# A graph-attention and expert-FFN kernel: token lists by one-hot products on PE, token rows gathered in the expert stage, one-hots of pass two on ACT alone

## Chip, cores and metric

The kernel runs on one core of a Trainium2 chip. The metric is device time in microseconds (us) of one execution, lower is better. A profiled execution gives the trace; its span is measured from the first to the last instruction.

## What is computed

The reference normalizes 6250 token rows of 256 numbers, runs one graph-attention layer over 100,000 edges (8 heads, scores per edge, a softmax over the edges of each destination, a weighted sum of value rows), a feed-forward block of width 1024, and then a layer of 8 experts. This last part is where most of the change lies:

```
gate_scores = x @ Wg + bg                      # x: layernorm of the rows so far, [6250, 256]
_, idx = jax.lax.top_k(gate_scores, 2)         # two experts of the eight for every token
mask = one_hot(idx, 8).sum(axis=-2)
h = gelu(einsum('td,edh->teh', x, W1) + b1)    # each expert: 256 -> 512 -> 256
y = einsum('teh,ehd->ted', h, W2) + b2
out = x_before + einsum('ted,te->td', y, mask) # the two experts' rows are added to the token's row
```

The other part that is touched is the weighted sum over edges: `out[dst] += attn * v[src]`, with the edges sorted by `dst`.

## The kernel before, in words

Everything is 128 rows high. The 6250 tokens are 49 windows of 128 (TOKEN_WINDOWS), padded to 50 (WINDOWS). The program is a row of phases, each a block in which the five engines run their own streams and meet at the end; semaphores order them inside. The phases are setup, node (q, k, v), scores (pass one over the edges), softmax, gather (pass two), attention output, FFN, routing, experts.

**Softmax** (`softmax_phase`, from L721). Beside its own work, SP writes a table `slots_table` in HBM full of zero rows, each with the number of a spare output row behind it (L763 to L767).

**Pass two** (`gather_phase`, from L871). 248 groups of four steps (UNIT = 4) are taken in 62 laps of four (RING = 4). For each group SP loads 4 x 128 value rows. POOL subtracts keys (`place`, L933) and copies the softmax weights beside the rows (L937). ACT makes three of the four 128 x 128 one-hot matrices: three ACTIVATE of |iota - place| into `far` (L913), then one Relu over all three (L918). DVE makes the fourth with one compare (`pick`, L953), multiplies the rows with the weights (`weigh`, L946) and adds the finished sum of the group before into the accumulator (`add`, L961). PE multiplies the one-hots with the rows (L994, four fp32 matmuls a group, each two records in the trace). DVE's order in a lap is pick and weigh for group j + 1, then add for group j; at the head of each lap it loads the four window numbers.

**Routing** (`route_phase`, from L1298). A gating loop goes over 25 pairs of windows: ACT normalizes two windows into `xn` (L1389, two buffers), PE transposes and multiplies with the gate weights, DVE copies. SP meanwhile issues the expert weights (two of 4 MB, two short ones) and the output's first value, `out<-r` (L1343 to L1351). Then a chain on DVE finds the two experts of each token and gives each of the 98 columns of 128 token choices its row in the slot table (`place`, L1491). A second loop sends the rows out: ACT normalizes each window once more with its token number behind it (L1401 to L1404), and POOL writes it with two indirect DMAs, one for each choice (L1370), 98 in all. The slot table is so sorted by expert, in 56 pairs of 128-row tiles (PAIRS); the second loop ends the phase.

**Experts** (`expert_phase`, from L1539). SP loads a pair of tiles from the slot table, four buffers ahead (L1569). PE transposes it (L1656), multiplies up (L1666) and down (L1677); ACT applies Gelu; DVE copies the transposed rows (L1606), copies the expert's up weights (L1607) and adds the bias (L1613). POOL adds the result into `out` with two indirect, accumulating DMAs a pair (L1588), waits until they have landed, and only then frees the buffer.

Of the kernel before, what the change touches and what calls it, by code (L numbers as in the profile page):

```python
# [20 lines left out]
P = 128  # L21
# [20 lines left out]
OUT_WINDOWS = TOKEN_WINDOWS + 2  # L42
PAIRS = (2 * TOKEN_WINDOWS * P + EXPERTS * (2 * P - 1)) // (2 * P)
# [404 lines left out]
UNIT = 4  # L448
# [272 lines left out]
def softmax_phase(nc, g, a):  # L721
# [3 lines left out]
    with ExitStack() as ctx:  # L725
# [10 lines left out]
        zeros = t.sb("zeros", [P, 2, D + 1])  # L736
        tps = [t.ps(f"mx_ps{u}", [P, 512]) for u in range(2)]
        row_ps = t.ps("row_ps", [P, 512])
        zeroed, slots_cleared = t.sem("mx_zeroed"), t.sem("mx_cleared")
# [11 lines left out]

        @block.gpsimd
        def _(pool):
            nc.gpsimd.memset(zeros[:, :, 0:D], 0.0).then_inc(zeroed, 1)

            for s in range(2):
                nc.gpsimd.iota(zeros[:, s, D:D + 1].bitcast(i32), [[0, 1]], base=(TOKEN_WINDOWS + s) * P,
                               channel_multiplier=1).then_inc(zeroed, 1)

        @block.sync  # L760
        def _(sp):

            sp.wait_ge(zeroed, 3)  # L763
            for s in range(2):
                sp.dma_start(a.slots_d.rearrange("(n s p) d -> p n s d", s=2, p=P)[:, :, s, :],
                             bcast(zeros[:, s:s + 1, :], [P, PAIRS, D + 1])).then_inc(slots_cleared, 16)
            sp.wait_ge(slots_cleared, 32)  # L767
# [103 lines left out]
def gather_phase(nc, g, a):  # L871
# [3 lines left out]
    with ExitStack() as ctx:  # L875
# [3 lines left out]
        BY_ACT = UNIT - 1  # L879
        far = t.sb("far_v", [P, 2, BY_ACT, P], bf16)  # L880
# [6 lines left out]
        far_ready, picked = t.sem("ag_far"), t.sem("ag_picked")  # L887
# [18 lines left out]
        def _(act):  # L906
            act.wait_ge(cleared, 2)
            with act.Fori(0, LAPS) as i:
                for r in range(RING):
                    j = i * RING + r  # L910
                    act.wait_ge(placed, j + 1)
                    for s in range(BY_ACT):
                        nc.scalar.activation(far[:, r % 2, s, :], g.iota_row[:], ACT.Abs, bias=place[:, r, s:s + 1],  # L913
                                             scale=-1.0).then_inc(far_ready, 1)

                    act.wait_ge(summed, j + 1)
                    act.wait_ge(far_ready, (j + 1 + RING) * BY_ACT)
                    nc.scalar.activation(onehot[:, r, 0:BY_ACT, :], far[:, r % 2, :, :], ACT.Relu,  # L918
                                         bias=one_p[:], scale=-1.0).then_inc(selected, 1)

        @block.gpsimd
        def _(pool):
            nc.gpsimd.memset(one_p[:], 1.0).then_inc(cleared, 1)
            pool.sem_inc(far_ready, RING * BY_ACT)
            pool.sem_inc(picked, RING)
            with pool.Fori(0, LAPS) as i:
                for r in range(RING):
                    j = i * RING + r
                    base = base_of(mybir.EngineType.Pool, j)

                    pool.wait_ge(far_ready, (j + 1) * BY_ACT)
                    pool.wait_ge(picked, j + 1)
# [7 lines left out]
        def _(dve):  # L940
# [8 lines left out]
            def pick(j, r):  # L949

                dve.wait_ge(placed, j + 1)
                dve.wait_ge(summed, j + 1)
                nc.vector.tensor_scalar(onehot[:, r % RING, BY_ACT, :], g.iota_row[:], place[:, r % RING, BY_ACT:UNIT], None,  # L953
                                        ALU.is_equal).then_inc(picked, 1)

# [19 lines left out]
            pick(0, 0)  # L975
# [7 lines left out]
        def _(pe):  # L983
            pe.sem_inc(summed, RING)
            with pe.Fori(0, LAPS) as i:
                for r in range(RING):
                    j = i * RING + r
                    pe.wait_ge(selected, j + 1)
                    pe.wait_ge(picked, j + 1 + RING)
# [308 lines left out]
def route_phase(nc, g, a):  # L1298
# [6 lines left out]
    RING = 4  # L1305
    with ExitStack() as ctx:
        t = Tools(nc, ctx)
        wg, bg = t.sb("wg", [P, KC, EXPERTS]), t.sb("bg", [P, EXPERTS])
        xn = t.sb("xn_r", [P, 2, 2, D])
# [14 lines left out]
        rows = t.sb("rows_r", [P, RING, D + 1])  # L1324
        tokens = t.sb("tokens", [P, W], i32)
        stage = t.sb("stage_r", [P, RING, 2], i32)
        tp = [t.ps(f"tp_r{u}", [P, 512]) for u in range(2)]
        gate_ps = [t.ps(f"gate_ps{u}", [P, 512]) for u in range(2)]
        count_ps = [t.ps(f"count_ps{n}", [P, 512]) for n in range(4)]
        w_in, weights_in, y_out = t.sem("rt_w_in"), t.sem("rt_weights_in"), t.sem("rt_y_out")  # L1330
# [3 lines left out]
        placed, row_ready = t.sem("rt_placed"), t.sem("rt_row")  # L1334
        sent = [t.sem(f"rt_sent{r}") for r in range(RING)]
        block = ctx.enter_context(nc.Block())

        @block.sync
        def _(sp):
# [10 lines left out]

            sp.dma_start(a.out.rearrange("(w p) d -> p w d", p=P), g.acc[:, 0:OUT_WINDOWS, 0:D]).then_inc(y_out, 16)  # L1351
            sp.wait_ge(weights_in, 64)
# [3 lines left out]
        def _(pool):  # L1356
# [3 lines left out]
            nc.gpsimd.iota(tokens[:], [[P, W]], base=0, channel_multiplier=1).then_inc(consts, 1)  # L1360
            pool.wait_ge(placed, 1)

            def send(w, r):


                pool.wait_ge(row_ready, w + 1)

                pool.sem_inc(g.carried, 1)
                for k in range(2):
                    nc.gpsimd.indirect_dma_start(  # L1370
                        out=a.slots_d, out_offset=bass.IndirectOffsetOnAxis(ap=stage[:, r, k:k + 1], axis=0),
                        in_=rows[:, r, :], in_offset=None).then_inc(sent[r], 16)

            with pool.Fori(0, W // RING) as i:
                for r in range(RING):
                    send(i * RING + r, r)
            for w in range(W // RING * RING, W):
                send(w, w % RING)
            for r in range(RING):
                pool.wait_ge(sent[r], 32 * len(range(r, W, RING)))  # L1380

        @block.scalar
        def _(act):
            def norm_pair(n, u):

                act.wait_ge(turned, n + 1)
                for s in range(2):
# [417 lines left out]
```

## Time and profile before

| | us |
|---|---|
| runs of the kernel before | 3107.79, 3113.05, 3104.19 |
| median | 3107.79 |
| the profiled execution's own time | 3098.65 |
| its span (first to last instruction) | 3096.4 |

The profiled execution is 9.1 us under the median of the runs. By stages, in us from the span's start: scores until 1267, softmax until 1383, pass two until 1938, attention output and FFN until 2418, the gating loop until 2484, the chain on DVE until 2509, the sending loop until 2645, the experts until the end. Busy times of a stage show which engine fills it; the timeline shows what an engine waited for (in brackets: idle time before the instruction and what ended it). The profile's DMA part gives each transfer's size and the time from issue to landing. "PEclk" is the clock that TensorE was granted, 1.00 being 2.4 GHz and 0.50 being 1.2 GHz.

### The profile page before, as it was taken

The page shows a single profiled execution, that of the slowest core. Times are in us where ns is not written, and L with a number is a line of the kernel's source. Part 1 is how long each engine was busy: PE and PEld are TensorE (multiplying, and loading weights), DVE is VectorE, ACT ScalarE, POOL GpSimd, SP SyncE. Part 2 cuts the span into 40 slices and gives each one's busy share as a digit, 9 for nine tenths or more (in the row PEclk, how much of TensorE's full clock was granted, in tenths as well). Part 3 has the DMA queues.
Part 4 walks back from the last instruction along what each step waited for, and adds up shares of the span by engine and source line. Part 5 has one row for each costly group of instructions (what it writes and reads, how often), then busy time and mean ns, then how long its engine had stood idle before and what let it go on. Part 6 is the DMA issues. An engine that isn't in the chain of part 4 may idle for free. (4 is left out here: it accounts for less than half of the span.)

```text
span 3096.4 us, 47642 instructions
## 1 busy us (share of the span) xinstructions
PE 2389.5 (77%) x9803; PEld 1824.4 (59%) x9804; DVE 1756.4 (57%) x2491; ACT 1116.6 (36%) x2450; POOL 1330.3 (43%) x1579
## 2 busy tenths in 40 slices
PE   2997777777777778318888888899999810799997
PEld 1655555554555555216666666568888810688886
DVE  6657667766667767888888888443333330122221
ACT  0223232323223323007777776333333412233332
POOL 2017777777777777104444444000000047244444
PEclk9998778788877777659999999999999655899999
DMA  5239999999999999926777877310000612244443
GB/s 135 95 120 345 341 342 343 338 341 342 340 342 343 339 341 343 255 59 205 243 243 242 242 242 235 92 36 17 17 20 17 212 58 104 55 69 68 71 69 54
DMA packets 479178, 597.13 MB, mean 193 GB/s; under 512 B 51539, under 2 KB 413094, under 8 KB 479032
## 3 DMA queue, kind: packets, MB, share of 16 engines
q0 software_dynamic: 87952, 247.12, 26.5%
q1 hardware_dynamic: 281249, 240.73, 26.3%
q10 hardware_dynamic: 109959, 109.07, 10.1%
q8 instruction: 8, 0.13, 0.0%
q14 instruction: 10, 0.08, 0.0%
HBM read 425.10 MB, written 171.66 MB: 193 GB/s over the span
## 5 line engine op out<-in xcount | busy, mean ns | idle before, releaser
L559 POOL DMA_INDIRECT x_or_keys<-kv_table,k_stage x832 | 787.2, 946 | 254.9 <-issue 228.2
L695 PE MATMUL q_ps<-r,onehotT 128*128 x1664 | 573.5, 506 | 98.7 <-ACT onehotT L627 98.3
L994 PE MATMUL sum_ps<-v_rows,onehot_v 128*128 128x264 f32 x1984 | 473.0, 392 | 81.8 <-issue 64.3
L695 PEld LDWEIGHTS q_ps<-r,onehotT 128*128 128x128 f32 x1664 | 400.6, 252 | 183.1 <-issue 114.8
L994 PEld LDWEIGHTS sum_ps<-v_rows,onehot_v 128*128 128x128 f32 x1984 | 363.4, 191 | 191.2 <-issue 112.8
L578 DVE TENSOR_TENSOR x_or_keys<-x_or_keys,ep_ps 128x1024 f32<-128x1024 f32 x208 | 253.5, 1219 | 250.3 <-DMA x_or_keys<-kv_table,k_stage 246.6
L1588 POOL DMA_INDIRECT out<-res_m,x_m x112 | 189.7, 1694 | 262.6 <-DVE res_m L1613 237.7
L946 DVE TENSOR_TENSOR v_rows<-v_rows 128x1024 f32<-128x1024 f32 x248 | 301.8, 1217 | 0.0
L633 ACT COPY k_stage<-src 128x4 int32 x204 | 39.4, 193 | 703.4 <-DVE x_or_keys L578 696.5
L585 DVE TENSOR_TENSOR x_or_keys<-x_or_keys,q_ps 128x1024 f32<-128x1024 f32 x208 | 252.6, 1215 | 67.7 <-PE q_ps L695 65.8
L913 ACT ACTIVATE far_v<-iota_row,place_v 128x128 bf16<-128x128 f32 x744 | 243.5, 390 | 107.7 <-POOL place_v L933 77.2
L679 PE MATMUL ep_ps<-we,ef 128*128 128x64 f32 x832 | 156.6, 318 | 148.7 <-DVE x_or_keys L578 132.2
L679 PEld LDWEIGHTS ep_ps<-we,ef 128*128 128x128 f32 x832 | 128.1, 221 | 212.1 <-issue 193.6
L590 DVE TENSOR_REDUCE scores<-x_or_keys 128x1024 f32 (+1 forms) x208 | 252.1, 1212 | 0.0
L1606 DVE COPY xT_m<-tp_m 128x512 f32<-128x512 f32 x56 | 38.7, 692 | 318.6 <-PE tp_m L1656 318.6
L933 POOL TENSOR_TENSOR place_v<-rel,first_key 128x4 f32 x248 | 165.0, 665 | 119.8 <-DVE onehot_v L953 57.3
L1357 POOL IOTA iota_p_r<- 128x1 f32 x1 | 0.1, 136 | 489.1 <-POOLq L1162 489.1
L1677 PE MATMUL y_ps_m<-expert_w,hT_m 128*128 x896 | 205.4, 383 | 3.7 <-issue 0.9
L1666 PE MATMUL h_ps_m<-xT_m,w_now 128*128 128x256 f32 x896 | 205.2, 383 | 2.9 <-DVE w_now L1607 2.9
L1666 PEld LDWEIGHTS h_ps_m<-xT_m,w_now 128*128 128x128 f32 x896 | 172.3, 193 | 26.8 <-DVE w_now L1607 1.8
L1677 PEld LDWEIGHTS y_ps_m<-expert_w,hT_m 128*128 128x128 f32 x896 | 166.3, 190 | 30.0 <-issue 9.7
L1275 PE MATMUL h_ps<-xT_f,w_f 128*128 128x256 f32 x800 | 178.9, 383 | 1.2 <-DVE xT_f L1210 1.2
(259 smaller groups left out, 3142.9 us busy)
## 6 DMA issues: line engine op xcount, KB each, us to landing
v_rows<-v_by_step SPq DMA_DIRECT2D x248, 512.0 KB, 4.3
v_by_step<-x_or_keys ACTq DMA_DIRECT2D x208, 512.0 KB
ef<-in_ef_t SPq DMA_DIRECT2D x832, 32.0 KB
slots_table<-zeros SPq DMA_DIRECT2D x2, 7196.0 KB, 45.6
x_m<-slots_table SPq DMA_DIRECT2D x56, 257.0 KB, 2.7
x_or_keys<-kv_table,k_stage POOLq DMA_INDIRECT x832
kv_table<-x_or_keys SPq DMA_DIRECT2D x50, 256.0 KB, 2.0
expert_w<-in_E SPq DMA_DIRECT2D x2, 4096.0 KB, 19.8
```

The costliest lines, as they stand in the source:

```text
L559: nc.gpsimd.indirect_dma_start(out=k[:, p, s, :], out_offset=None, in_=a.kv_d, in_offset=bass.IndirectOffsetOnAxis(ap=stage[:, p, s:s + 1] ...
L578: nc.vector.tensor_tensor(rows, rows, bcast(ep, [P, UNIT, HEADS, DH]), ALU.add).then_inc(ep_used, 1)
L585: nc.vector.tensor_tensor(rows, rows, q_ps[slot % 2][:].rearrange("p (s c) -> p s c", s=UNIT), ALU.mult).then_inc(q_used, 1)
L590: nc.vector.tensor_reduce(out=g.scores[:, bass.ds(n * UNIT, UNIT), :], in_=k[:, slot % BODY, :, 0:D].rearrange("p s (h d) -> p s h d", d=D ...
L679: last = nc.tensor.matmul(ep_ps[slot % 2][:, s * 2 * DH:(s + 1) * 2 * DH], ef[:, slot % BODY, s, :], we[:], start=True, stop=True)
L695: last = nc.tensor.matmul(q_ps[p % 2][:, s * D:(s + 1) * D], onehotT[:, p % 2, s, :], g.q[:, bass.ds(win, 1), :].rearrange("p o d -> p (o ...
L913: nc.scalar.activation(far[:, r % 2, s, :], g.iota_row[:], ACT.Abs, bias=place[:, r, s:s + 1], scale=-1.0).then_inc(far_ready, 1)
L946: nc.vector.tensor_tensor(rows, rows, bcast(v[:, r % RING, :, D:ACC][:, :, :, None], [P, UNIT, HEADS, DH]), ALU.mult).then_inc(weighted, 1)
L994: last = nc.tensor.matmul(sum_ps[r][:, 0:ACC], onehot[:, r, s, :], v[:, r, s, :], start=(s == 0), stop=(s == UNIT - 1))
L1588: nc.gpsimd.indirect_dma_start(out=a.out, out_offset=bass.IndirectOffsetOnAxis(ap=x[:, r, s, D:D + 1].bitcast(i32), axis=0), in_=res[:, r ...
L1666: last = nc.tensor.matmul(h_ps[f][:, 0:2 * P], w1[:, u, c * EH + f * P:c * EH + (f + 1) * P], xT[:, u, c, :], start=(c == 0), stop=(c == K ...
L1677: last = nc.tensor.matmul(y_ps[u][:, s * D:(s + 1) * D], hT[:, u, f, s * P:(s + 1) * P], g.w2[:, bass.ds(expert, 1), f, :].rearrange("p o ...
```

## The change

1. **The slot table is gone.** The softmax phase no longer clears it, and the routing phase no longer sends rows into it. Instead SP stores each pair of normalized windows to an HBM table `xn_table` as the gating loop makes it (25 stores of 256 KB, four buffers `xn`, ACT waits until the buffer's earlier store has landed), and one window of zeros for padding.
2. **Token lists by products.** From the row number of each token choice, DVE makes in seven sets of 14 columns a one-hot of the tile (128 x 1568 numbers a set, one instruction) and, for each column, a one-hot of the lane times the token's number (128 x 128). PE sums the 98 products into one 128 x 112 matrix: entry (lane, tile) is the token of that slot, plus one. Three instructions turn empty slots into spare rows.
3. **The expert stage gathers.** POOL fetches the 2 x 128 token rows of a pair with two indirect DMAs from `xn_table`, three pairs ahead of the accumulating ones; SP has no work there. POOL waits for the landing of the adds of pair n only ahead of those of pair n + 1.
4. **Pass two:** ACT makes all four one-hots (four ACTIVATE, Relu over 512 columns); DVE's `pick` is gone.

```
 gather_phase
-                    for s in range(BY_ACT):
+                    for s in range(UNIT):
                         nc.scalar.activation(far[:, r % 2, s, :], g.iota_row[:], ACT.Abs, bias=place[:, r, s:s + 1],
                                              scale=-1.0).then_inc(far_ready, 1)
...
-                    nc.scalar.activation(onehot[:, r, 0:BY_ACT, :], far[:, r % 2, :, :], ACT.Relu,
+                    nc.scalar.activation(onehot[:, r, :, :], far[:, r % 2, :, :], ACT.Relu,
                                          bias=one_p[:], scale=-1.0).then_inc(selected, 1)
...
-                        pick(j + 1, r + 1)
                         weigh(i, j + 1, r + 1)
                     add(j, r, wins[r])
 route_phase, SP (behind out<-r)
+            sp.dma_start(xn_w[:, WINDOWS, :], zeros[:]).then_inc(zeros_out, 16)
+            def store(n, r):
+                sp.wait_ge(xn_ready, n + 1)
+                sp.dma_start(xn_w[:, bass.ds(n * 2, 2), :], xn[:, r, :, :]).then_inc(xn_out[r], 16)
 route_phase, ACT
+            def norm_pair(n, r, trip):
                 act.wait_ge(turned, n + 1)
+                act.wait_ge(xn_out[r], trip * 16 + 16)
...
+            for r in range(XR):
+                act.sem_inc(xn_out[r], 16)
 route_phase, DVE
-            nc.vector.tensor_copy(g.place[:], place[:]).then_inc(placed, 1)
+            for n in range(SETS):
+                if n >= 2:
+                    dve.wait_ge(tokens_sum, n - 1)
+                cols = slice(n * SET, (n + 1) * SET)
+                nc.vector.tensor_tensor(in_tile[:, n % 2, :, :], bcast(g.iota_row[:, None, 0:TILES], [P, SET, TILES]),
+                                        bcast(tile_f[:, cols][:, :, None], [P, SET, TILES]), ALU.is_equal).then_inc(hot_tile, 1)
+                for k in range(SET):
+                    nc.vector.tensor_scalar(in_lane[:, n % 2, k, :], g.iota_row[:], lane_f[:, col], token[:, col],
+                                            ALU.is_equal, ALU.mult).then_inc(hot_lane, 1)
 route_phase, PE
+            for n in range(SETS):
+                pe.wait_ge(hot_tile, n + 1)
+                for k in range(SET):
+                    pe.wait_ge(hot_lane, n * SET + k + 1)
+                    last = nc.tensor.matmul(token_ps[:, 0:TILES], in_lane[:, n % 2, k, :], in_tile[:, n % 2, k, :],
+                                            start=(n + k == 0), stop=(n == SETS - 1 and k == SET - 1))
+                last.then_inc(tokens_sum, 1)
 expert_phase, POOL
+            def gather(n):
+                if n >= RING:
+                    pool.wait_ge(turned, n - RING + 1)
+                for s in range(2):
+                    tile = 2 * n + s
+                    nc.gpsimd.indirect_dma_start(
+                        out=x[:, r, s, :], out_offset=None, in_=a.xn_d,
+                        in_offset=bass.IndirectOffsetOnAxis(ap=g.token_of[:, tile:tile + 1], axis=0)).then_inc(x_in[r], 16)
+            def add(n):
+                if n >= 1:
+                    pool.wait_ge(added, n * 32)
+                    pool.sem_inc(left, 1)
+                pool.wait_ge(res_ready, n + 3)
+                for s in range(2):
+                    tile = 2 * n + s
+                    nc.gpsimd.indirect_dma_start(
+                        out=a.out, out_offset=bass.IndirectOffsetOnAxis(ap=g.token_of[:, tile:tile + 1], axis=0),
+                        in_=res[:, n % 2, s, :], in_offset=None, compute_op=ALU.add).then_inc(added, 16)
+            for n in range(PAIRS):
+                if n + RING - 1 <= LAST:
+                    gather(n + RING - 1)
+                add(n)
```

The order of instructions shows three places. First DVE in pass two, the head of a lap, before (group_row holds the window numbers, r is the accumulator, v_rows the value rows):

```order
L476 TENSOR_LOAD group_row
L951 REGISTER_ALU
L953 TENSOR_SCALAR onehot_v<-iota_row,place_v 128x128
L944 ISA
L946 TENSOR_TENSOR v_rows<-v_rows 128x4x256
L959 REGISTER_ALU
L960 REGISTER_ALU
L961 ISA
L961 TENSOR_TENSOR r<-r,sum_ps 128x264
```

and the same place now:

```order
L477 TENSOR_LOAD group_row
L923 ISA
L924 REGISTER_ALU
L925 TENSOR_TENSOR v_rows<-v_rows 128x4x256
L931 REGISTER_ALU
L932 REGISTER_ALU
L933 ISA
L933 TENSOR_TENSOR r<-r,sum_ps 128x264
```

The compare that stood ahead of each multiplication of the rows is gone; the load of the window numbers at the lap's head and the addition behind stay where they were.

Second, SP's end of the routing phase now (w, b are the expert weights; r holds the rows so far); before, it ended with `out<-r`:

```order
L1320 DMA expert_w<-in_E 128x16x512
L1322 DMA expert_w<-in_E 128x32x256
L1325 DMA expert_b<-in_eb 128x32x1
L1326 DMA expert_b<-in_eb 128x2048
L1328 DMA out<-r 128x51x256
L1330 DMA xn_table<-zeros_r 128x256
L1336 UNCONDITIONAL_BRANCH
L1336 ISA
L1334 ISA
L1334 DMA xn_table<-xn_r 128x2x256
```

All stores of normalized rows stand behind the weights and `out<-r` on SP.

Third, POOL in the expert phase, a lap of the loop before (x_m is the pair's input with the row numbers behind it):

```order
L1588 DMA out<-res_m,x_m 6528x256 x2
L1591 ISA
L1584 REGISTER_ALU
L1588 DMA out<-res_m,x_m 6528x256 x2
L1591 ISA
```

and now, written out for all 56 pairs:

```order
L1561 DMA x_m<-xn_table,token_of 128x256 x8
L1575 DMA out<-res_m,token_of 6528x256 x2
L1561 DMA x_m<-xn_table,token_of 128x256 x2
L1575 DMA out<-res_m,token_of 6528x256 x2
L1561 DMA x_m<-xn_table,token_of 128x256 x2
L1575 DMA out<-res_m,token_of 6528x256 x2
```

Two gathers came in between the adds of each two pairs, and eight stand ahead of the first.

## Rows read from the trace of the kernel before

**Rows 1.** Busy time by stage: gating loop, sending loop, experts (stretch; length, engines, PEclk, DMA).

```profile
2418.00:2484.00 66.00, 61.98 (x300) 61.49 (x300) 22.00 (x52) 27.07 (x50) 0.95 (x3) 0.50 0.77 245
...
2509.00:2645.00 136.00, 0.00 (x0) 0.00 (x0) 2.80 (x12) 37.64 (x147) 94.19 (x98) 0.50 0.27 95
2645.00:3096.00 451.00, 423.90 (x2016) 364.62 (x2016) 111.41 (x168) 136.03 (x252) 189.75 (x112) 0.97 0.41 65
```

**Rows 2.** Timeline of routing: start, duration, engine, line, out<-in [idle before].

```profile
2426.45 1.09 ACT L1389 ACTIVATE xn_r<-r,mv 128x256 f32 x2 [1.61 <-PE tp_r L1509]
...
2445.74 0.43 SPq L1351 DMA_DIRECT2D out<-r  x1
...
2483.43 0.17 DVE L1434 COPY gs<-gate_ps 128x16 f32<-128x16 f32 x1 [1.40 <-PE gate_ps L1519]
...
2507.36 1.55 DVE L1491 TENSOR_REDUCE place_f<-ran 128x98 f32<-128x784 f32 x1
...
2633.66 0.96 POOL L1370 DMA_INDIRECT slots_table<-rows_r,stage_r  x1 [0.30 <-issue]
2645.28 44.49 SPq L1569 DMA_DIRECT2D x_m<-slots_table  x7
2648.19 1.12 PE L1656 MATMUL tp_m<-ident,x_m 128*128 128x128 f32 x4 [149.56 <-DMA x_m<-slots_table]
```

**Rows 3.** DMA issues of the routing phase: size of each, us from issue to landing.

```profile
out<-r SPq DMA_DIRECT2D x1, 6528.0 KB, 23.1
slots_table<-rows_r,stage_r POOLq DMA_INDIRECT x98, 2.6
...
expert_b<-in_eb SPq DMA_DIRECT2D x1, 16.0 KB, 23.5
```

**Rows 4.** Timeline of DVE and PE in pass two, one lap of four groups.

```profile
1602.41 3.80 PE L994 MATMUL sum_ps<-v_rows,onehot_v 128*128 128x264 f32 x16 [0.81 <-issue]
...
1606.44 3.80 PE L994 MATMUL sum_ps<-v_rows,onehot_v 128*128 128x264 f32 x16 [0.23 <-issue]
...
1608.61 0.43 DVE L961 TENSOR_TENSOR r<-r,sum_ps 128x264 f32 x1 [0.49 <-PE sum_ps L994]
...
1609.53 0.28 DVE L953 TENSOR_SCALAR onehot_v<-iota_row,place_v 128x128 f32<-128x128 f32 x1 [0.50 <-issue]
...
1609.73 1.22 DVE L946 TENSOR_TENSOR v_rows<-v_rows 128x1024 f32<-128x1024 f32 x1
...
1611.05 3.80 PE L994 MATMUL sum_ps<-v_rows,onehot_v 128*128 128x264 f32 x16 [0.81 <-issue]
```

**Rows 5.** Timeline of ACT: one group of pass two, and a Relu of 512 columns in pass one.

```profile
1255.74 0.72 ACT L627 ACTIVATE onehotT<-far,one_p 128x512 f32<-128x512 bf16 x1
...
1609.91 0.98 ACT L913 ACTIVATE far_v<-iota_row,place_v 128x128 bf16<-128x128 f32 x3
...
1610.92 0.61 ACT L918 ACTIVATE onehot_v<-far_v,one_pv 128x384 f32<-128x384 bf16 x1
...
1611.44 0.97 ACT L913 ACTIVATE far_v<-iota_row,place_v 128x128 bf16<-128x128 f32 x3
```

**Rows 6.** Timeline where pass two ends: last instruction, first of the next phase.

```profile
1937.28 0.43 DVE L961 TENSOR_TENSOR r<-r,sum_ps 128x264 f32 x1 [1.82 <-PE sum_ps L994]
1938.19 0.38 SPq L1039 DMA_DIRECT2D wo<-in_Wo  x1
```

**Rows 7.** Timeline of one pair in the expert phase, DVE and POOL.

```profile
2673.90 0.69 DVE L1613 TENSOR_TENSOR res_m<-y_ps_m,expert_b 128x512 f32<-128x512 f32 x1 [2.18 <-PE y_ps_m L1677]
...
2675.40 1.56 POOL L1588 DMA_INDIRECT out<-res_m,x_m  x1 [3.60 <-DVE res_m L1613]
...
2677.26 1.88 POOL L1588 DMA_INDIRECT out<-res_m,x_m  x1 [0.30 <-issue]
...
2678.37 0.68 DVE L1607 COPY w_now<-expert_w 128x1024 f32 x1
```

**Rows 8.** Costliest groups on the page: indirect gathers of 128 rows in pass one.

```profile
L559 POOL DMA_INDIRECT x_or_keys<-kv_table,k_stage x832 | 787.2, 946 | 254.9 <-issue 228.2
```

More of the change, by code:

```diff
@@ L1359, in _ @@
             nc.gpsimd.memset(ones[:], 1.0).then_inc(consts, 1)
[L1360 to L1380, printed above, removed]
+            nc.gpsimd.iota(token[:].rearrange("p (w k) -> p w k", k=2), [[P, W], [0, 2]], base=1, channel_multiplier=1,
+                           allow_small_or_imprecise_dtypes=True).then_inc(consts, 1)
+            nc.gpsimd.memset(zeros[:], 0.0).then_inc(consts, 1)
+            nc.gpsimd.iota(spare_row[:].rearrange("p (n s) -> p n s", s=2), [[0, TILES // 2], [P, 2]], base=W * P + 1,
+                           channel_multiplier=1, allow_small_or_imprecise_dtypes=True).then_inc(consts, 1)
         @block.scalar
         def _(act):
-            def norm_pair(n, u):
+            def norm_pair(n, r, trip):
                 act.wait_ge(turned, n + 1)
+                act.wait_ge(xn_out[r], trip * 16 + 16)
                 for s in range(2):
                     w = n * 2 + s
-                    last = nc.scalar.activation(xn[:, u, s:s + 1, :], g.acc[:, bass.ds(w, 1), 0:D], ACT.Identity,
+                    last = nc.scalar.activation(xn[:, r, s:s + 1, :], g.acc[:, bass.ds(w, 1), 0:D], ACT.Identity,
                                                 bias=g.mv2[:, 1, bass.ds(w, 1)], scale=g.mv2[:, 0, bass.ds(w, 1)])
@@ L1393, in _ @@
             act.sem_inc(turned, 2)
-            with act.Fori(0, WINDOWS // 4) as i:
-                for u in range(2):
-                    norm_pair(i * 2 + u, u)
-            norm_pair(WINDOWS // 2 - 1, 0)
-            act.wait_ge(placed, 1)
-            def norm_row(w, r):
-                nc.scalar.activation(rows[:, r:r + 1, 0:D], g.acc[:, bass.ds(w, 1), 0:D], ACT.Identity,
-                                     bias=g.mv2[:, 1, bass.ds(w, 1)], scale=g.mv2[:, 0, bass.ds(w, 1)])
-                nc.scalar.copy(rows[:, r, D:D + 1].bitcast(i32), tokens[:, bass.ds(w, 1)])
-                nc.scalar.copy(stage[:, r, :], g.place[:, bass.ds(w * 2, 2)]).then_inc(row_ready, 1)
-            for r in range(RING):
-                norm_row(r, r)
-            with act.Fori(0, W // RING - 1) as i:
-                for r in range(RING):
-                    act.wait_ge(sent[r], i * 32 + 32)
-                    norm_row(i * RING + r + RING, r)
-            for w in range(W // RING * RING, W):
-                act.wait_ge(sent[w % RING], w // RING * 32)
-                norm_row(w, w % RING)
+            for r in range(XR):
+                act.sem_inc(xn_out[r], 16)
+            with act.Fori(0, WINDOWS // 8) as i:
+                for r in range(XR):
+                    norm_pair(i * XR + r, r, i)
+            norm_pair(WINDOWS // 2 - 1, 0, WINDOWS // 8)
         @block.vector
@@ L1525, in _ @@
             turn(0, 0)
-            with pe.Fori(0, WINDOWS // 4) as i:
-                for u in range(2):
-                    turn(i * 2 + u + 1, 1 - u)
-                    gates(i * 2 + u, u)
+            with pe.Fori(0, WINDOWS // 8) as i:
+                for r in range(XR):
+                    turn(i * XR + r + 1, (r + 1) % XR)
+                    gates(i * XR + r, r % 2)
             gates(WINDOWS // 2 - 1, 0)
```

123 lines of the change are left out of this document (53 added, 70 removed).

## Prediction

> **What bounds the kernel now.** I read the chain of waits first: it ends in the expert stage and follows PE through all of it. Then the busy times by stage, to see which engine fills each stage that the change touches, and the timeline of each at its seams.
>
> In the expert stage PE is busy for 423.90 of 451 us at a granted clock of 0.97, that is 7.57 us for each of the 56 pairs [rows 1]. The change leaves PE's work there as it is, so nothing is won in this stage; it can only be lost, on POOL. In the sending loop PE does nothing, DVE 2.80 us, and POOL issues 98 indirect DMAs in 94.19 of 136 us [rows 1]. From the end of the last reduction that gives `place` (2507.36 + 1.55 = 2508.91) to PE's first transpose of the experts (2648.19) 139.3 us pass [rows 2]. This stretch is what the change goes for. The third place is pass two: a lap of four groups takes 1611.05 - 1602.41 = 8.64 us, of which PE idles 0.81 + 0.23 and works 2 x 3.80; both idle stretches end when DVE has multiplied the next rows [rows 4].
>
> **Softmax.** The two clearing transfers lie on SP beside DVE's chain, which does not wait for them. Taking them out is costed at nothing, and nothing is uncovered by it.
>
> **Pass two.** Without the compare, DVE comes to each multiplication 0.20 us earlier (1609.73 - 1609.53) [rows 4]. PE's two idle stretches a lap end with that multiplication, so they shrink to about 0.61 and 0.03: 0.40 us a lap, 62 laps, 25 us. What is late next is again the lap's head: between addition (1608.61) and compare (1609.53) DVE loads the window numbers [rows 4], and this stays. ACT gets a fourth ACTIVATE and a longer Relu. A group takes it 1611.44 - 1609.91 = 1.53 us; one more ACTIVATE is at most 0.98 / 3 = 0.33, and the Relu grows from 0.61 to 0.72 as in pass one [rows 5]: 1.97 us, 7.9 us a lap against the 8.24 that is left. That is a small reserve. Bounds: no gain (ACT takes the lead) and 1.04 us a lap, 64 us (PE never idles). I take 25 us.
>
> **Gating loop.** The stores stand behind `out<-r` on SP's queue. That this queue hands out its work in order shows in a 16 KB load issued behind the two large weight loads: it took 23.5 us to land [rows 3]. `out<-r` was issued at 2445.74 and landed 23.1 us later, at 2468.8 [rows 2, 3]. The zeros (128 KB) and the first store (256 KB) follow at the same rate, 6528 KB in 23.1 us, in 1.4 us. ACT has four buffers; the fifth pair of windows, normalized at 2426.45 before [rows 2], now waits for the first store, until 2470.2. From there all goes on at the old pace, so the loop ends 43.8 us later. Queued behind ACT's wait are PE's transposes and DVE's copies of the loop, and then the whole chain to `place`. Lower bound: if the store overtakes, it is issued some 0.9 us behind `out<-r` and lands 2.6 us later, as a POOL transfer does [rows 3]; 22.8 us.
>
> **Token lists.** No row shows these products. DVE: a tile one-hot has 1568 columns; the multiplication of 1024 columns took 1.22 us [rows 4], so 1.87 each, 13.1 for seven. A lane one-hot is the compare of 128 columns: 0.28 us, the next instruction started 0.20 after it [rows 4]; 98 of them 19.6 to 27.4 us. Behind them comes the small table of experts, at most the 2.80 us that DVE had in the sending loop [rows 1]. Together 35.5 to 43.3 us. PE: 98 fp32 products are 196 records. In the gating loop 300 records took 61.98 us at a clock of 0.50 [rows 1], 0.207 each; 196 take 40.5, and 2.1 for the first set, 42.6 us. At the full clock DVE would set the pace. The clock in this loop is the open point: PE was busy for nearly all of the gating loop and was granted 0.50, while in the expert stage it had 0.97 [rows 1]. I take the middle of 35.5 and 42.6, 39 us. The Trainium skill, TensorE: Matmul & The Clock Gate, Part 1, says that a PE that is kept busy is let up to 2.4 GHz. By it the products would hide behind DVE, the lists would take 35.5 us and the whole change 3.5 us less; the gating row does not bear it out, PE having been busy there at 1.2 GHz.
>
> **Short instructions.** Four on 98 columns before the lists and three on 112 after them: 7 x 0.28 at most, 2.0 us.
>
> **End of the phase.** The last send was issued at 2633.66 and landed some 2.6 later, yet SP's next load came at 2645.28: 9.0 us that only an end of a phase with fresh POOL transfers shows [rows 2, 3]. At the end of pass two it was 1938.19 - 1937.71 = 0.5 [rows 6]. The routing phase now has no POOL transfer, so I take 0.5, and 9.0 as the other end.
>
> **First rows of the experts.** Two gathers of 0.95 [rows 8], each with 0.30 ahead as at [rows 7], and 2.6 to landing [rows 3], counted from the second issue: 0.30 + 0.95 + 0.30 + 2.6 = 4.2 us.
>
> Sum of routing: 43.8 + 2.0 + 39 + 0.5 + 4.2 = 89.5 instead of 139.3, a gain of 50 us.
>
> **Experts.** From the end of the bias addition (2674.59) POOL's two adds of a pair are issued by 2679.14, 4.55 us later [rows 7]. Two gathers add 2 x (0.30 + 0.95) = 2.5 [rows 7, 8]: 7.05 us against PE's 7.57. The landing of the adds is waited for behind the gathers and is hidden by them. The reserve is 0.5 us a pair, so I cost it at nothing; from 1.21 us for a gather on, POOL sets the pace. Two prices of the adds stand side by side: 1.56, and 1.88 for the one that ended (2679.14) just behind DVE's copy of the weights (2678.37 + 0.68) [rows 7]. The Trainium skill, SBUF — State Buffer, section SBUF: two separate sides, says that an fp32 copy of DVE within SBUF shuts GpSimd out of the port by which it writes descriptors, until the copy ends, and advises SP or ACT for the DMA; this change moves the loads the other way. By that rule one transfer a pair ends with the copy, which the 4.55 has in it already, so the sum stays; the row agrees.
>
> **Sum:** 25 + 50 = 75 us. The profiled execution would go from 3098.65 to about 3024. The median of the runs stands 9.1 us above it; from 3107.79 the forecast is **3033 us**.
>
> **Rivals.**
>
> *ACT takes over in pass two.* For it: 1.97 us of its work a group against 2.06 of the lap, and it also waits for POOL's keys and for free buffers. Against it: it runs up to three groups ahead of PE. The lap stays 8.64 and only the 50 us remain: 3058.
>
> *The stores are not held by `out<-r`.* For it: nothing but that a store is small. Against it: the 16 KB load [rows 3]. The gating loop is 22.8 us late, not 43.8; gain 96, 3012 us.
>
> *POOL sets the pace of the experts; slower.* POOL now issues four indirect DMAs a pair instead of two. Once it runs late it loses its place beside DVE's copies, and every transfer can meet one. If each costs the dearest add, 1.88 [rows 7], a pair takes 0.81 + 4 x 1.88 + 3 x 0.30 = 9.23 us (0.81 from bias addition to the first add), 1.66 over PE's 7.57. In 53 pairs with a gather that is 88 us, more than the 75 won: 3121 us. It decides from 1.82 us for each of the four. Against it: the gather of pass one cost 0.95 beside a busy DVE [rows 8]. With prices between, a part of the gain goes, 3033 to 3108.
>
> *The phase's end stays 9.0 us* is inside the range of the forecast: 3042.
>
> **How the numbers follow.** Forecast 0.52, its own range 3018 to 3050 (lists 35.5 to 43.3, end of the phase to 9.0, lap 8.1 to 8.4); ACT in pass two 0.18; stores not held 0.10; POOL, a part 0.10, POOL in full 0.10. A measurement here can tell 0.3%, some 9 us, from no change. Slower by more than that is POOL in full, but for its lowest prices: 0.09. Within it: the edge of both POOL cases, 0.04. Faster: 0.87. For 8 in 10 the range takes in the stores not held below and ACT in pass two with some of POOL above: 3005 to 3075.
>
> **What would show it.** Right: in the gating loop ACT idles some 44 us ahead of the fifth pair, ended by the store's DMA; lists of 36 to 43 us with DVE or PE busy throughout; no 9 us at the phase's end; a lap of pass two near 8.24 us with DVE's load at its head as the only long wait; experts at 7.57 us a pair with POOL idle a little in each. Wrong: waits of PE for `x_m` or of DVE for `left` in the experts, ACT as releaser of PE in pass two, products slower than 0.45 us each, or a gating loop without the gap.

## The result and the profile after

The changed kernel takes 3025.98 us (median of 4 runs, 3014.16 to 3034.69) against 3109.1 for the kernel before (4 runs, 3104.19 to 3113.05): a ratio of 0.9731, 95% interval 0.9691 to 0.9771. Forecast were 3033 us and a range of 3005 to 3075. The profiled execution of the changed kernel took 3020.53 us, its span is 3018.8, 77.6 less than before. By stages (us, from the two traces):

| stage, from where to where | before | after | measured | forecast |
|---|---|---|---|---|
| up to pass two's first product | 1399.8 | 1403.7 | +3.9 | 0 |
| pass two, first product to end of last addition | 537.9 | 517.4 | -20.5 | -25 |
| attention output and FFN, to SP's first issue of routing | 480.5 | 487.0 | +6.5 | 0 |
| routing, to PE's first transpose of the experts | 229.9 | 179.4 | -50.5 | -50 |
| experts, to the end | 448.2 | 431.2 | -17.0 | 0 |

The code of the third row is the same in both kernels; over the twelve kernels traced here it takes 480 to 498 us. The first row lost the two clearing transfers of the softmax phase; it takes 1399.8 to 1404.1 us in the four kernels with them and 1400.5 to 1405.1 in the eight without, so nothing of them is seen.

Busy times by stage of the changed kernel, which answer to [rows 1] (stretch; length, PE, PEld, DVE, ACT, POOL, PEclk, DMA share, GB/s): gating loop, chain to `place`, lists, experts.

```profile
2408.00:2515.00 107.00, 62.14 (x300) 61.56 (x300) 21.69 (x51) 26.96 (x50) 2.38 (x5) 0.50 0.66 214
2515.00:2541.00 26.00, 5.59 (x8) 2.52 (x8) 20.66 (x40) 0.00 (x0) 0.00 (x0) 0.57 0.00 0
2541.00:2582.00 41.00, 30.02 (x196) 28.99 (x196) 40.51 (x120) 0.00 (x0) 0.00 (x0) 0.83 0.00 1
2587.00:3019.00 432.00, 415.15 (x2016) 364.20 (x2016) 111.36 (x168) 136.03 (x252) 295.90 (x222) 0.98 0.43 68
```

PE's work in the gating loop is what it was, but the loop is 41 us longer. In the lists DVE is busy throughout and PE is not. The timeline of SP and ACT in the routing phase shows the 41 us (answers to [rows 2]):

```profile
2408.17 0.38 SPq L1317 DMA_DIRECT2D wg<-in_Wg  x1
...
2435.60 0.43 SPq L1328 DMA_DIRECT2D out<-r  x1
2436.08 18.11 SPq L1330 DMA_DIRECT2D xn_table<-zeros_r  x1
2454.57 4.24 SPq L1334 DMA_DIRECT2D xn_table<-xn_r  x4
```

```profile
2460.16 2.07 ACT L1365 ACTIVATE xn_r<-r,mv 128x256 f32 x4 [45.31 <-DMA xn_table<-xn_r]
```

ACT stands for 45.31 us ahead of the fifth pair of windows, until the first store has landed. The fifth pair comes 2460.16 - 2408.17 = 52.0 us after SP's first issue, 8.2 before (2426.45 in [rows 2]): 43.8 us later, as forecast. Beyond the forecast, SP itself was held for 18.11 us in the issue of the zeros behind `out<-r`.

Timeline at the seam to the experts, lists to first gather and transpose:

```profile
2578.51 2.37 DVE L1470 SCALAR_TENSOR_TENSOR of_pair<-iota_row,pair_ends,of_pair 1x56 f32<-1x56 f32 x8
...
2581.95 0.22 DVE L1479 CAST token_of<-spare_row 128x112 int32<-128x112 f32 x1
2583.51 1.01 POOL L1561 DMA_INDIRECT x_m<-xn_table,token_of  x1 [172.93 <-SPq L1532]
2584.83 0.95 POOL L1561 DMA_INDIRECT x_m<-xn_table,token_of  x1 [0.30 <-issue]
...
2587.59 1.11 PE L1644 MATMUL tp_m<-ident,x_m 128*128 128x128 f32 x4 [8.65 <-DMA x_m<-xn_table,token_of]
```

Between the phases lie 1.3 us (2582.17 to 2583.51), where the kernel before had 9.0; from the first gather to PE 4.1 us.

Pass two, one lap of PE and DVE with ACT's Relu (answers to [rows 4, 5]):

```profile
1605.71 0.72 ACT L899 ACTIVATE onehot_v<-far_v,one_pv 128x512 f32<-128x512 bf16 x1
...
1606.94 3.80 PE L963 MATMUL sum_ps<-v_rows,onehot_v 128*128 128x264 f32 x16 [0.65 <-ACT onehot_v L899]
...
1609.10 0.43 DVE L933 TENSOR_TENSOR r<-r,sum_ps 128x264 f32 x1 [0.64 <-PE sum_ps L963]
...
1609.59 1.23 DVE L925 TENSOR_TENSOR v_rows<-v_rows 128x1024 f32<-128x1024 f32 x1
...
1610.91 3.80 PE L963 MATMUL sum_ps<-v_rows,onehot_v 128*128 128x264 f32 x16 [0.18 <-issue]
...
1613.08 0.43 DVE L933 TENSOR_TENSOR r<-r,sum_ps 128x264 f32 x1 [0.63 <-PE sum_ps L963]
...
1614.04 1.23 DVE L925 TENSOR_TENSOR v_rows<-v_rows 128x1024 f32<-128x1024 f32 x1 [0.53 <-DMA v_rows<-v_by_step]
...
1615.36 0.91 PE L963 MATMUL sum_ps<-v_rows,onehot_v 128*128 128x264 f32 x3 [0.65 <-ACT onehot_v L899]
```

The two idle stretches of PE are 0.65 and 0.18 in this lap instead of 0.81 and 0.23. Its second stretch is longer than usual: averaged over the laps of the two traces, 0.83 and 0.23 became 0.65 and 0.06, and a lap fell from 8.66 to 8.32 us. The rows name ACT's Relu as what ended the longer one; but the Relu had ended at 1605.71 + 0.72 = 1606.43, half a microsecond before PE started, while the multiplication of 1614.04 ended at 1615.27, just before PE's 1615.36. Experiment 3 decides between them.

The costliest groups of the page, first the kernel before, then the changed one:

```profile
L994 PE MATMUL sum_ps<-v_rows,onehot_v 128*128 128x264 f32 x1984 | 473.0, 392 | 81.8 <-issue 64.3
```

```profile
L963 PE MATMUL sum_ps<-v_rows,onehot_v 128*128 128x264 f32 x1984 | 474.0, 392 | 60.5 <-ACT onehot_v L899 53.9
```

PE's idle time in pass two fell by 21.3 us, close to the stage's 20.5.

Experts, POOL and DVE in one pair (answers to [rows 7, 8]):

```profile
2863.02 3.62 PE L1654 MATMUL h_ps_m<-xT_m,w_now 128*128 128x256 f32 x16
2863.33 0.69 DVE L1601 TENSOR_TENSOR res_m<-y_ps_m,expert_b 128x512 f32<-128x512 f32 x1 [2.19 <-PE y_ps_m L1665]
...
2864.86 1.62 POOL L1575 DMA_INDIRECT out<-res_m,token_of  x1 [1.02 <-DVE res_m L1601]
...
2866.79 1.78 POOL L1575 DMA_INDIRECT out<-res_m,token_of  x1 [0.31 <-issue]
...
2867.81 0.68 DVE L1595 COPY w_now<-expert_w 128x1024 f32 x1
2868.88 1.02 POOL L1561 DMA_INDIRECT x_m<-xn_table,token_of  x1 [0.30 <-issue]
...
2870.20 0.98 POOL L1561 DMA_INDIRECT x_m<-xn_table,token_of  x1 [0.30 <-issue]
2870.37 3.62 PE L1654 MATMUL h_ps_m<-xT_m,w_now 128*128 128x256 f32 x16
2870.76 0.69 DVE L1601 TENSOR_TENSOR res_m<-y_ps_m,expert_b 128x512 f32<-128x512 f32 x1 [2.27 <-PE y_ps_m L1665]
```

From the end of the bias addition to the end of the second gather 7.16 us pass (forecast 7.05); the next bias addition comes 7.43 us after the first. DVE's steps alternate between 7.43 and 7.26, while PE's products come 7.35 apart (2863.02, 2870.37). POOL keeps up, but barely: it has 0.27 us to spare in this pair. Three of the 56 bias additions wait for POOL in the trace, a sign that the prediction had listed as wrong; at one of them a step is 7.88 us instead of 7.43, and those 0.45 us are all that it cost.

### The profile page after: what moved, and what is told of

Same layout as the page of the kernel before. It is cut to its first block and busy times, and to the rows that moved or that the text cites. A ratio compares the mean times of both kernels' runs of the same rounds, so it can differ in the third digit from the quotient of the medians.

```text
span 3018.8 us, 46602 instructions
## 1 busy us (share of the span) xinstructions
PE 2422.4 (80%) x9999; PEld 1856.2 (61%) x10000; DVE 1750.0 (58%) x2354; ACT 1165.3 (39%) x2551; POOL 1320.2 (44%) x1592
## 5 line engine op out<-in xcount | busy, mean ns | idle before, releaser
L894 ACT ACTIVATE far_v<-iota_row,place_v 128x128 bf16<-128x128 f32 x992 | 314.0, 387 | 49.4 <-POOL place_v L912 29.1
L1575 POOL DMA_INDIRECT out<-res_m,token_of x112 | 187.0, 1670 | 97.8 <-DVE res_m L1601 73.7
L1561 POOL DMA_INDIRECT x_m<-xn_table,token_of x112 | 111.8, 998 | 206.7 <-SPq L1532 172.9
L912 POOL TENSOR_TENSOR place_v<-rel,first_key 128x4 f32 x248 | 150.0, 605 | 111.9 <-ACT far_v L894 104.6
L899 ACT ACTIVATE onehot_v<-far_v,one_pv 128x512 f32<-128x512 bf16 x248 | 179.0, 722 | 8.0
```

Of the source, the lines that this page charges most:

```text
L1575: nc.gpsimd.indirect_dma_start(out=a.out, out_offset=bass.IndirectOffsetOnAxis(ap=g.token_of[:, tile:tile + 1], axis=0), in_=res[:, n % 2, ...
```

## Experiments

Ratios are against runs of the kernel before on the same chip, with 95% intervals; stage times come from each run's trace. Several chips were used, so two experiments compare better by their ratios than by their times.

**1. The parts one by one.** Pass two of the change alone, put into the kernel before:

```diff
-        BY_ACT = UNIT - 1
-        far = t.sb("far_v", [P, 2, BY_ACT, P], bf16)
+        far = t.sb("far_v", [P, 2, UNIT, P], bf16)
...
-                        pick(j + 1, r + 1)
```

> The kernel before with the change's pass two alone (all four one-hots by ACT, no compare on DVE). Theory: the parts of the change add up, and pass two is worth its 20 us by itself: first PE record to last addition 517 us instead of 538, PE's idle time there 60 instead of 82, the whole 3089 us; the expert pair stays at 7.57 us and SP's first load stays 9.0 us behind the last send's landing. Rival A: the 20 us come from elsewhere (less DMA or another clock), pass two stays at 538 and the whole at 3109. Rival B: pass two is worth the forecast 25 us when alone: 3084.

Measured: 3092.54 us, ratio 0.9956 [0.9926, 0.9986]; pass two 516.9 us, PE idle 59.6. The stage gives its 21 us by itself; the whole shows 14 [4, 23], an interval that includes the 21. In the profiled run attention output and FFN took 488.0 us, 7.5 more than in the kernel before.

The reverse, the change with the old pass two (the same lines, signs turned):

> The changed kernel with the old pass two (three one-hots by ACT, one compare on DVE). Theory: pass two goes back to 538 us, all else stays as in the change: routing 179, expert pair 7.34, end of the experts as in the change; 3026 + 20 = 3046 us, a gain of 63 on the kernel before. Rival: the 17 us of the experts are variation between runs and not the change's; then only the 50 us of routing remain, 3059 us, with a pair at 7.57.

Measured: 3048.01 us, ratio 0.9793 [0.9723, 0.9862]; pass two 539.1, routing 179.0, first transpose of the experts to the end 430.6 us. In the trace the parts add up, and the experts' 17 us come with the change.

**2. The gating stall.** SP's order turned:

```diff
+            sp.wait_ge(consts, 4)
+            sp.dma_start(xn_w[:, WINDOWS, :], zeros[:]).then_inc(zeros_out, 16)
...
+            store(WINDOWS // 2 - 1, 0)
             sp.dma_start(g.w1[:].rearrange("p e (c n) -> p (e c) n", c=KC),
...
             sp.dma_start(a.out.rearrange("(w p) d -> p w d", p=P), g.acc[:, 0:OUT_WINDOWS, 0:D]).then_inc(y_out, 16)
-            sp.wait_ge(consts, 4)
-            sp.dma_start(xn_w[:, WINDOWS, :], zeros[:]).then_inc(zeros_out, 16)
...
-            store(WINDOWS // 2 - 1, 0)
```

> The changed kernel with SP's order in the routing phase turned: gate weights, zeros and the token-row stores first, the expert weights and out<-r behind the last store. Theory: the stall of 44 us in the gating loop is the order of SP's queue and nothing else; the fifth pair of windows is normalized some 8 us after SP's first issue instead of 52, the stores end some 75 us after it, the weights and out<-r another 47 us later, 122, still ahead of the end of the token lists at about 135; the whole 3026 - 44 = 2982 us. Rival A: the stores are slow because the DMA engines are full, in whatever order; then the weights and out<-r push the end of the phase, and under 15 us are won. Rival B: the weights behind the stores are late: the phase ends with their landing, each us past 135 is lost again, 2990 to 3010.

Measured: 2975.36 us, ratio 0.9566 [0.9511, 0.9622]; routing 138.0 us instead of 179.4. Its timeline of SP, and ACT's fifth pair:

```profile
2404.03 0.38 SPq L1317 DMA_DIRECT2D wg<-in_Wg  x1
...
2406.51 56.00 SPq L1325 DMA_DIRECT2D xn_table<-xn_r  x25
2462.56 0.46 SPq L1331 DMA_DIRECT2D expert_w<-in_E  x1
...
2489.35 0.44 SPq L1339 DMA_DIRECT2D out<-r  x1
```

```profile
2412.24 1.09 ACT L1365 ACTIVATE xn_r<-r,mv 128x256 f32 x2 [1.68 <-PE tp_r L1489]
```

```profile
2404.00:2475.00 71.00, 61.97 (x300) 61.48 (x300) 27.02 (x60) 27.07 (x50) 2.38 (x5) 0.50 0.43 150
```

The fifth pair comes 8.2 us after SP's first issue and waits only for PE; the gating loop (last row, busy times as above) takes 71 us (66 before, 107 in the change). `out<-r`, 24.3 us to landing here, has landed by 2513.7, 23 us ahead of the end of the lists. The stall was the order of one queue. Whether a second queue for the stores would have done the same was not run.

**3. Pass two: who is late?** In the changed kernel, the multiplication two groups ahead of the addition:

```diff
-                        weigh(i, j + 1, r + 1)
+                        weigh(i, j + 2, r + 2)
```

> The changed kernel with DVE multiplying the rows of pass two two groups ahead of the addition instead of one. The rows name ACT's one-hots as what ends PE's idle time in pass two of the changed kernel (53.9 of 60.5 us). Theory: that name is wrong, ACT had ended 0.4 us earlier and it is still DVE's multiplication, late behind the addition and the loading of the window numbers; with it ahead PE's idle time falls from 60 to 25 us or less, pass two from 517 to 480 to 490, until ACT's 7.7 us a lap and its waits for POOL bind; the whole 3026 - 30 = 2996 us. Rival: ACT does set the pace, as the rows say; PE's idle time stays at 55 to 60, pass two at 515, the whole within 5 us of 3026.

Measured: 3015.52 us, ratio 0.969 [0.9645, 0.9734]; pass two 502.4 us.

```profile
L964 PE MATMUL sum_ps<-v_rows,onehot_v 128*128 128x264 f32 x1984 | 473.4, 392 | 46.1 <-ACT onehot_v L899 38.8 <-issue 4.7
```

PE's idle time fell by 14 us with ACT's work unchanged. So the multiplication was late, at least for that part, and the name in the rows misled; half of the gain expected stayed out (experiment 5). Together with the stores ahead:

> The changed kernel with both: SP's stores ahead of the large transfers, and the multiplication of pass two two groups ahead. Theory: the two add up, 3026 - 44 - 30 = 2952 us (a clock lower than in either alone would show in the shares). Rival: ACT binds pass two, then 2978 as with the stores alone.

Measured: 2967.24 us, ratio 0.9548 [0.9513, 0.9582]; pass two 502.8, routing 136.7. In the trace the two add up (15 and 43 us); of the whole only 8 us below the stores alone are seen, on another chip, and the intervals of the two ratios overlap. Attention output and FFN, the same code, took 491.1 us in this trace and 481.0 in that one.

**4. The lists: DVE or PE?** On top of that, ACT makes five of fourteen lane one-hots:

```diff
-                for k in range(SET):
+                for k in range(SET - BY_ACT):
...
+                    nc.scalar.activation(in_lane[:, n % 2, SET - BY_ACT + k, :], far[:, n % 2, k, :], ACT.Relu,
+                                         bias=token[:, c0:c0 + 1], scale=minus[:, c0:c0 + 1]).then_inc(hot_act, 1)
```

> As the one with both, and of the fourteen lane one-hots of each set ACT makes five (distance, then Relu with the token's number as scale and bias) and DVE nine. Theory: DVE alone sets the pace of the token lists, 5.29 us a set; with nine lane one-hots a set takes it 1.7 + 9 x 0.26 = 4.0, so the lists fall from 37 to 29 us, less what PE at its granted clock then needs (28 records a set at 0.15 us are 4.2): 7 to 9 us off the run with both. Rival: PE at a low clock sets the pace (0.2 us a record, 5.8 us a set); nothing is won or up to 3 us lost.

Measured: 2959.86 us, ratio 0.9534 [0.9497, 0.9571]; routing 129.0 instead of 136.7 us. Two sets in its timeline of DVE, 4.00 us apart instead of 5.29:

```profile
2495.04 1.81 DVE L1482 TENSOR_TENSOR in_tile<-iota_row,tile_f_r 128x1568 f32<-128x1568 f32 x1
2496.74 2.42 DVE L1486 TENSOR_SCALAR in_lane<-iota_row,lane_f_r,token_r 128x128 f32<-128x128 f32 x9
2499.04 1.82 DVE L1482 TENSOR_TENSOR in_tile<-iota_row,tile_f_r 128x1568 f32<-128x1568 f32 x1
```

DVE sets the pace of the lists, and still does.

**5. What holds pass two then?** First, one of the sixteen one-hots of a lap back on DVE:

```diff
+            pick(1)
             weigh(0, 1, 1)
...
+                        if (r + 2) % RING == SHARED:
+                            pick(j + 2)
                         weigh(i, j + 2, r + 2)
```

> All that helped (stores ahead, multiplication two groups ahead, five lane one-hots by ACT), and in pass two DVE makes one of the sixteen one-hots of a lap, ACT fifteen. Theory: with the multiplication ahead ACT sets the pace of pass two, 4 x 1.92 = 7.68 us a lap and its waits for POOL's places, 8.1 in all; one ACTIVATE of 0.32 us less brings it to 7.8, PE's own 7.6 a lap is the next bound: pass two from 502 to 482 to 490, the whole 2960 - 15 = 2945 us. Rival: DVE, with 4 x (1.22 + 0.43) + 0.28 + its waits for the rows' DMA, takes the lead; nothing is won, 2960.

Measured: 2956.0 us, ratio 0.9523 [0.9474, 0.9571]; pass two 507.4 us. The rival: nothing won, and the stage is 4.7 us longer than without it (502.7 in the run before). Then eight row buffers instead of that:

```diff
-    RING = 4
+    RING = 8
+    HALF = 4
...
-        onehot = t.sb("onehot_v", [P, RING, UNIT, P])
+        onehot = t.sb("onehot_v", [P, HALF, UNIT, P])
```

> As the run with shared lists, and in pass two eight buffers instead of four for the value rows (and laps of eight groups); all else of pass two as there, ACT making all one-hots. Theory: with the multiplication ahead, what is left over ACT's 7.7 us per four groups (pass two 502 us, 8.1) comes from buffers that come free late: DVE waits 112 us in sum for the rows' DMA, ACT at times for POOL's places, which stand behind POOL's copy into the same buffers. With eight both waits go, four groups take 7.7 to 7.8 us and pass two falls to 482 to 490, the whole from 2960 to about 2945. Rival: DVE's wait for the rows is slack, ACT's chain alone holds pass two; it stays within 5 us of 502 and the whole at 2960.

Measured: 2932.12 us, ratio 0.9425 [0.9372, 0.9478], the fastest of all; pass two 477.7 us.

```profile
L965 PE MATMUL sum_ps<-v_rows,onehot_v 128*128 128x264 f32 x1984 | 477.1, 400 | 17.7 <-ACT onehot_v L900 17.7
```

```profile
L965 PEld LDWEIGHTS sum_ps<-v_rows,onehot_v 128*128 128x128 f32 x1984 | 359.8, 190 | 134.8 <-ACT onehot_v L900 84.4
```

Buffers had not been free in time: in the run of experiment 3 DVE waited 103.4 us for the rows' DMA between 1440 and 1900 us, here no such wait is left. (Laps of eight also halve the loads of the window numbers; the two were not separated.) PE has no idle time left in the loop by the first row, but its products are longer there (400 ns on average instead of 392), and the second row shows its weight loads waiting for ACT's one-hots. Between 1440 and 1860 us ACT waits for nothing and is busy 412.90 of 420 us. A lap of four groups takes 7.67 us in the trace: four times ACT's 1.92, against PE's 2 x 3.80. So it is ACT that sets the pace here, with PE close behind.

**6. The experts' 17 us.** The kernel before with more buffers for the expert rows:

```diff
-    RING = 4
+    RING = 8
```

> The kernel before with eight buffers for the expert rows x_m instead of four, so that SP loads a pair's rows four pairs earlier. Theory: in the kernel before every second pair starts late because its rows land just when PE wants to transpose them (a load can only start when the adds of four pairs before have landed); with eight buffers the pair falls from 7.57 to 7.34 us, PE's idle time before the transposes and products of the experts falls by some 12 us, the whole goes from 3109 to 3096 us. Rival: the 7.57 has another cause (POOL's adds, the clock, instruction fetch); the pair stays at 7.57 and the whole at 3109.

Measured: 3090.72 us, ratio 0.9955 [0.9922, 0.9988]; first to last bias addition 399.6 us (kernel before 412.4, change 400.0). A late pair in the kernel before:

```profile
2674.14 15.62 SPq L1569 DMA_DIRECT2D x_m<-slots_table  x3
...
2676.97 0.43 PEld L1656 LDWEIGHTS tp_m<-ident,x_m 128*128 128x128 f32 x4 [0.17 <-DMA x_m<-slots_table]
...
2677.76 3.32 PEld L1677 LDWEIGHTS y_ps_m<-expert_w,hT_m 128*128 128x128 f32 x16 [0.35 <-issue]
...
2681.63 0.69 DVE L1613 TENSOR_TENSOR res_m<-y_ps_m,expert_b 128x512 f32<-128x512 f32 x1 [2.57 <-PE y_ps_m L1677]
...
2688.97 0.69 DVE L1613 TENSOR_TENSOR res_m<-y_ps_m,expert_b 128x512 f32<-128x512 f32 x1 [2.18 <-PE y_ps_m L1677]
```

The load is issued at 2674.14, lands some 2.7 us later (the median of these loads), and PE wants it then. The bias additions at 2673.90 [rows 7], 2681.63 and 2688.97 are 7.73 and 7.34 us apart, and so it goes on: most steps are 7.35 and 7.6 to 8.4 in turn. With eight buffers all but the last two steps are 7.34 or 7.35. PE's weight loads (PEld) waited in the stage (us in total, times, longest):

```profile
PEld y_ps_m L1677 <- issue: 9.7, 26, 0.8
PEld tp_m L1656 <- issue: 3.0, 10, 0.5
PEld tp_m L1656 <- DMA x_m<-slots_table: 2.0, 8, 0.3
```

With eight buffers not one of these waits is left. They give 12.8 us here; in the change the same stretch is 12.4 of the 17 us shorter. The rest, 4.5, is at the program's end (17.4 us from the last bias addition before, 12.9 in the change). First POOL's loops written out, there and in the sending loop:

```diff
-            with pool.Fori(0, PAIRS // RING) as i:
-                for r in range(RING):
-                    add(i * RING + r, r)
-            for n in range(PAIRS // RING * RING, PAIRS):
+            for n in range(PAIRS):
                 add(n, n % RING)
```

> The kernel before with POOL's two loops (98 sends, 112 adds) written out instruction by instruction; nothing else differs. Theory: the long end of these two phases (in the kernel before SP's first load starts 9.0 us after the last send has landed, and the program ends some 8 us after the last add has landed, against 2.8 us in the changed kernel, whose POOL code is written out) belongs to the end of POOL's loop; both shrink by 4 to 6 us, last bias addition to end of program from 17.4 to about 12.9, the whole by about 10 us to 3096; the expert pair stays at 7.5 us. Rival: the ends belong to fresh POOL transfers, as the prediction took them; both stay, 3106.

Measured: 3108.78 us, ratio 1.0014 [0.999, 1.0038]; last bias addition to the end 17.0 us, as before (17.4). That theory fell. The records of the phase's closing lines show POOL's closing instruction. Kernel before, sending loop and experts, then the change, experts (line, count: duration in ns, start):

```profile
L1306 POOLq DRAIN  x1: 8063/8063/8063, 2636.5 to 2636.5; - x1
```

```profile
L1544 POOLq DRAIN  x1: 6752/6752/6752, 3089.4 to 3089.4; - x1
```

```profile
L1532 POOLq DRAIN  x1: 2179/2179/2179, 3016.4 to 3016.4; - x1
```

In these two phases it starts when the last transfer has landed, and the phase ends with it. These durations return within 0.01 us in every kernel traced: 8.06 and 6.75 in the four with the old routing and experts, 2.18 in the eight others. A program of its own, run once, measures the price:

> A program of its own that computes nothing of the reference: sixteen phases one after the other in which POOL issues nothing but indirect transfers of 128 rows of 1 KB (scatters 2, 14, 49, 98, 112, 196; adds 14, 48, 98, 112, 196; gathers 98, 112, 196; gathers and adds two by two, 112 and 224 in all), waits until all have landed and ends the phase. Read is POOL's closing instruction (DRAIN), which in the kernel before takes 8.06 us behind 98 sends and 6.75 us behind 112 adds, and in the changed kernel 2.18 us behind 112 gathers and 112 adds. Theory A: the price goes with the kind: scatters and adds leave 6 to 8 us of work, gathers none; both phases of gathers and adds end in about 2 us, all phases of adds in about 6.8, whatever their number. Theory B: it grows with the number of transfers since the last closing (2 scatters well under 1 us, 196 over 12). Theory C: POOL puts its bookkeeping off and does it in portions, so that what is left at the end goes up and down with the number and has no order by kind; then 112 adds give 6.75 and 98 scatters about 8 again, as in the kernel before, and the mixed 224 about 2.2.

Measured, us of POOL's DRAIN by number of transfers:

| | 2 | 14 | 48 or 49 | 98 | 112 | 196 | 224 |
|---|---|---|---|---|---|---|---|
| scatters | 0.21 | 1.19 | 4.04 | 8.04 | 9.19 | 7.22 | |
| gathers | | | | 8.04 | 9.19 | 7.22 | |
| adds | | 1.19 | 3.96 | 5.60 | 6.73 | 4.08 | |
| gathers and adds | | | | | 6.00 | | 7.47 |

```profile
L186 POOLq DRAIN  x1: 8041/8041/8041, 264.7 to 264.7; - x1
```

```profile
L252 POOLq DRAIN  x1: 6734/6734/6734, 1560.5 to 1560.5; - x1
```

98 scatters and 112 adds cost here what they cost in the kernel before. Up to 112 scatters the price is 0.082 us for each; by 196 part was paid on the way. Scatters and gathers cost the same, so Theory A falls, and B holds for small numbers alone. C is nearest, but not shown: that work is put off and done in portions is a guess that fits the table, and its 2.2 for the mixed 224 missed (7.47). What sets off a portion is open, and so is why the change's order of gathers and adds left 2.18.

## Why the prediction was right, and where it was not

*Gating loop*: 43.8 us for the fifth pair, as forecast and by the mechanism named, the order of SP's queue; the reduction to `place` ends 41.4 us later after SP's first issue. The price could have been avoided (experiment 2).

*Lists*: lists and table of experts 40.0 us (2541.28 to 2581.30), forecast 39. The middle taken between DVE's price and PE's was near, but it is DVE alone that sets the pace, at 0.262 us a lane one-hot, near its upper bound (experiment 4). PE's clock, the open point, was 0.83 on average in the lists, so its products hid. By the Trainium skill's rule (TensorE: Matmul & The Clock Gate, Part 1) a PE that is kept busy gets up to 2.4 GHz: in the gating loop it was granted 0.50 (1.2 GHz) again, with the stall and without (busy 61.97 of 71 us in experiment 2), so the trace does not bear the rule out there.

*End of the phase*: 1.3 us, forecast 0.5. The prediction's reason, fresh POOL transfers, was right: 8.06 of the 9.0 us are POOL's DRAIN. What POOL does in it stays open.

*Pass two*: 20.5 us, forecast 25. The mis-sized term is the 0.20 us for each multiplication. From the start of the addition to the end of the multiplication 2.34 us became 2.19 at the lap's head (1608.61 to 1610.95 in [rows 4]; 1613.08 to 1615.27): the multiplication does not start quite as early as the compare did. On average over the laps the two idle stretches lost 0.18 and 0.17 us, 0.33 us a lap with roundings instead of 0.40. The rival that ACT takes over did not come, though the rows name ACT; only with eight row buffers does it (experiment 5).

*Experts*: costed at nothing, measured -17.0. Here a step failed: "The change leaves PE's work there as it is, so nothing is won in this stage". The work was the same, but 7.57 us was not PE's pace: PE needs 7.35 (2863.02 to 2870.37, and the even steps of experiment 6), and waited for rows that a shortage of buffers made late; the busy time that the prediction divided by 56 counts part of such stalls as work (423.90 us before, 415.15 after, for the same 2016 records). The gathers run three pairs ahead and took this away; the shorter DRAIN gave 4.5 us more. The rival that POOL sets the pace stayed away, by 0.27 us in the pair shown, less than the 0.5 forecast. The Trainium skill's rule on the shared port (SBUF — State Buffer, SBUF: two separate sides) agrees as before: the add of 1.78 us ends at 2868.57, 0.08 behind DVE's copy (2867.81 + 0.68), the other took 1.62. In this trace 52 of the 56 second adds end 0.08 or 0.09 us behind a copy; the other four, with no copy at their end, took 1.55 to 1.59.

Routing's 50 us were forecast by their mechanism. That the sum, 75 us against 77.6 measured, was so near is luck: an unforeseen gain of 17 met a shortfall of 4.5 and 10 us more in stages where nothing was forecast. The rest of the 7 us between 3033 and 3026 is the distance from the profiled execution to the median, 9.1 us assumed and 5.5 here.

## What to carry to other kernels

Before a stage is called bound by its busiest engine, compare that engine's steps in one loop: steps of unequal length, as 7.35 and 7.73 here, can hide a wait, and a run with more buffers shows it. A PE that is booked busy without a gap can still be waiting: look at its weight loads. Put small transfers that someone waits for ahead of large ones on the same queue. Where a row names a releaser that had ended long before, look for the instruction that ended just before the start.

## What was not expected of the hardware

POOL's DRAIN at the end of a phase costs time after everything has landed: 0.08 us for each indirect transfer of 128 rows up to 112 scatters or gathers, 9.19 us, and less than in proportion beyond that. It was on the path where POOL ended last, in the sending loop and the experts. Behind the 832 gathers of pass one in the kernel before, it ends at 1265.7, 9.4 us after the issue of the last gather had ended, and is hidden by DVE, whose phase ends 0.4 us later (its record there begins before that gather, so its own length can't be read from it). And an issue on SP can itself be held: 18.11 us for a 128 KB store behind a 6528 KB one.
